# A graph network kernel on one Trainium2 core: the eighth edge tile of every group by columns, 52 on VectorE and 76 on ScalarE

## The chip, the cores and the metric

One core of one Trainium2 chip. The metric is the device time of one execution in microseconds (us). The kernel before has a median of 5463.7 us over 3 runs, from 5463.6 to 5465.64.

## What is computed

The graph has 12,500 nodes with 64 features and 200,000 edges (`src`, `dst`), sorted by target. Two graph convolutions come first, then an edge network, which is the part that the change touches:

```python
h = relu(layernorm(x))
x = x + relu(gcn(relu(gcn(h, W1, b1)), W2, b2))     # two passes over the edges
h = relu(layernorm(x))
# third pass, with the nodes' own loops added to the edges
edge_features = concat([h[src], h[dst]], axis=-1)   # 64 + 64
m = relu(edge_features @ eW1 + eb1)                 # 128 wide
agg = segment_sum(m @ eW2 + eb2, dst, N)
out = x + agg / max(counts, 1)
```

## The kernel before, in words

**Tiles.** The sorted edges are cut into G = 196 groups of 1024 edges, eight tiles of 128 edges each. Since the edges are sorted, the targets of one group lie in a window of 128 nodes, so that the sum over a group is a product with a one-hot matrix of 128 columns, added into a resident sum at the group's base. The program makes four passes over the groups: degrees, first convolution, second convolution, and the edge pass. Each pass is a loop whose body holds eight groups written out, one for each of SLOTS = 8 gather buffers (`for_groups`, line 295); from group 184 on, the groups are written out with no loop. Below, a *round* is one execution of that body, eight groups.

**The edge pass.** The product of `[h[src], h[dst]]` with eW1 is split: a source table h·eW1[0:64] and a target table h·eW1[64:128] + eb1 lie in HBM. For each group g:

- POOL gathers the source rows of each tile from the source table, one indirect DMA for each tile (`gather_group`, line 609; the count of tiles is `pool_tiles`).
- SyncE loads the window of the target table (`b_win`) and the targets' places in the window, copied to all partitions (`rel_bc`).
- DVE (VectorE) makes the one-hot matrix `onehot_t` from `rel_bc` (`make_onehot_t`, line 978).
- PE (TensorE) expands the window's rows to edges, eight products of `onehot_t` with `b_win` into `ps_e` (`expand`, line 1461).
- DVE adds the gathered rows: `hidden = ps_e + gath` (`add_messages`, line 989), and copies the next indices of that buffer for POOL (line 835), which lets POOL gather eight groups ahead.
- ACT (ScalarE) takes the relu (`relu_messages`, lines 1243 and 1245).
- PE sums the messages into the window with the second one-hot matrix (`sum_group`, line 1349), which DVE made (line 816), and DVE adds the result to the resident sum (`add_window`, line 832).

**The tile by columns.** In the groups of seven of the eight buffers, the eighth tile is not gathered by POOL. Instead the columns h[src] of its 128 edges are copied, one instruction of four bytes a partition for each edge, out of the transposed h that lies in `acc`, into `edge_cols` (a part of `spare`). DVE copies the first EDGE_DVE of them (line 866), ACT the rest (line 1137). Each copy takes its address from a register, and the registers are loaded up to VALUES = 16 at a time (`load_addresses`, line 350). PE then adds `edge_cols`ᵀ·eW1[0:64] to the eighth tile of `ps_e` (line 1466), and ACT takes the relu of that tile from `ps_e` (line 1243). The groups of the last buffer (FULL_SLOT = 7) have all eight tiles gathered by POOL.

**The order of the work.** It is written out by hand. The body of group g is, on DVE: `onehot_t` of group g + 2, the sum's window of group g, `onehot` of g + 2, the first 16 columns of g + 4, `add_messages` of g + 2, the other columns of g + 4. On PE: the sum of group g, then the expansion of g + 2, whose last product waits for the columns of both engines. On ACT: the relu of group g, then its columns of g + 4. Since buffer 7 has no columns, the body of buffer 3 copies none, on DVE and on ACT. Between bodies, small pieces of work for the output run once a round (`finish` on DVE in the body of buffer 3, lines 1029 and 1034; `stage_for_output` on ACT, line 1122; a product on PE, line 1332), in 22 of the rounds, from group 16 on.

```python
def has_columns(p, g, s):
    return not (p == "edge" and s == FULL_SLOT) and not (isinstance(g, int) and g >= G - 1)
```

Of the kernel before, what the change touches and what calls it, by code (L numbers as in the profile page):

```python
# [21 lines left out]
SLOTS = 8  # L22
# [8 lines left out]
COL_TILE = GT - 1  # L31
COL_BUFS = 4
VALUES = 16
EDGE_DVE, EDGE_FIRST = 48, VALUES
EDGE_AHEAD = 4
FULL_SLOT = SLOTS - 1
OUT_BUFS = 3
COL_AHEAD = 3
HALF = SLOTS // 2
# [6 lines left out]
def gnn_program(nc, x, src, dst, w1, b1, w2, b2, ew1, eb1, ew2, eb2, out):  # L46
# [6 lines left out]
    G = -(-E // GE)  # L53
# [36 lines left out]

    def has_columns(p, g, s):

        return not (p == "edge" and s == FULL_SLOT) and not (isinstance(g, int) and g >= G - 1)

    def pool_tiles(p, g, s):

        return COL_TILE if has_columns(p, g, s) else tiles(g)

    def pool_count(p, g, s):

        return uses(g, s, SLOTS) * (16 * (COL_TILE if has_columns(p, 0, s) else GT)) + 16 * pool_tiles(p, g, s)
# [9 lines left out]
    def index_half(p, s):  # L111

        return PASSES.index(p) * HALVES - HALVES + s // HALF

    def uses(g, s, ring):

        return g // ring if isinstance(g, int) else (g - s % ring) // ring

    with ExitStack() as ctx:
# [228 lines left out]
        def load_addresses(eng, row, base=U_BASE):  # L348

            _, values = nc.values_load_multi_w_load_instructions(  # L350
                row, engines=[eng.engine], min_val=base, max_val=base + 4 * (N - 1),
                skip_runtime_bounds_check_because="sources are nodes, at most N - 1")
            return [nc.s_assert_within(v - base, 0, 4 * (N - 1), skip_runtime_bounds_check_because=
                                       "sources are nodes, at most N - 1") for v in values]
# [14 lines left out]
        def column_steps(eng, copy, p, first, end, copied):  # L369

            for g in range(COL_AHEAD):
                copy_columns(eng, copy, p, g, g, first, end, copied)

            def step(g, s):
                if has_columns(p, g + COL_AHEAD, s):
                    copy_columns(eng, copy, p, g + COL_AHEAD, (s + COL_AHEAD) % SLOTS, first, end, copied)
            return step

        def copy_edge_columns(eng, copy, g, s, first, end, copied=None):

            if not has_columns("edge", g, s):
                return
            half = index_half("edge", s)
            eng.wait_ge(col_idx_loaded[half % 2], (half // 2 + uses(g, s, SLOTS)) * 16 + 16)
            if not (isinstance(g, int) and g < COL_BUFS):
                eng.wait_ge(expanded, g - COL_BUFS + 3)
            eng.sem_inc(any_turn, 1)
            out = edge_cols[:, s % COL_BUFS, :].bitcast(U8)
            for e in range(first, end, VALUES):
                row = edge_idx[0:1, half % 2, s % HALF, e:min(e + VALUES, end)]  # L390
                for j, node in enumerate(load_addresses(eng, row, H_BASE)):
                    last = copy(out[:, 4 * (e + j):4 * (e + j) + 4], h_bytes[:, bass.ds(node, 4)])
            if copied is not None:
                last.then_inc(copied, 2 if s + 1 == FULL_SLOT else 1)

        def load_bases(eng, g):

# [256 lines left out]
        def _(dve):  # L654
# [326 lines left out]
            def edge_columns(g, s):  # L981
                copy_edge_columns(dve, take_column, g, s, 0, EDGE_FIRST)
                copy_edge_columns(dve, take_column, g, s, EDGE_FIRST, EDGE_DVE, cols_by_dve)
# [26 lines left out]
            def edge_group(g, s):  # L1010
                two_ahead = not isinstance(g, int) or g + 2 < G
                if two_ahead:
                    make_onehot_t(g + 2, (s + 2) % SLOTS)
                add_window("edge", g, s, H)
                if two_ahead:
                    make_onehot("edge", g + 2, s % 2)
                later = (g + EDGE_AHEAD, (s + EDGE_AHEAD) % SLOTS)
                has_later = not isinstance(g, int) or g + EDGE_AHEAD < G
                if has_later:
                    copy_edge_columns(dve, take_column, *later, 0, EDGE_FIRST)  # L1020
                if two_ahead:
                    add_messages(g + 2, (s + 2) % SLOTS)
                if has_later:
                    copy_edge_columns(dve, take_column, *later, EDGE_FIRST, EDGE_DVE, cols_by_dve)
# [497 lines left out]
```

## Time and profile before

| | |
|---|---|
| median of 3 runs | 5463.7 us |
| profiled execution, its time / its span | 5466.27 us / 5464.5 us |
| busy over the span: PE, DVE, ACT, POOL | 54%, 67%, 85%, 73% |
| indirect gathers of the edge pass on POOL | 1392, mean 984 ns |
| column copies of the edge pass: ACT / DVE | 13680, 1364.9 us busy / 8208, 567.3 us busy |
| mean granted TensorE clock | 0.679 of full speed |

A group of instructions has a busy time and a mean duration; copies of ACT and DVE overlap their neighbours, so the busy time divided by the count is what one of them adds, 0.100 us on ACT and 0.069 us on DVE. Register loads, branches and semaphores are not counted as busy: they show as idle time that ended by "issue", or in the chain of waits as DVEq, ACTq or POOLq. Each product of the program is two matmuls in the trace (float32), so an expansion shows as 16. "PEclk" is the granted TensorE clock as a share of full speed, 1.0 being 2.4 GHz and 0.5 being 1.2 GHz.

### The profile page before, as it was taken

To read this page: it belongs to the slowest core of one execution; us is meant where nothing else is said; L and a number is where in the kernel's file an instruction comes from. 1 tells how busy PE (TensorE), PEld (TensorE's weight loads), DVE (VectorE), ACT (ScalarE), POOL (GpSimd) and SP (SyncE) were. 2 spreads that over 40 slices of the span, in tenths; PEclk is the share of its full clock that TensorE was granted. 3 is DMA by queue.
4 is the path that set the end of the run, shared out by engine and by line. 5 is a ranking of instruction groups with operands and counts; after the bars stand their busy time and mean duration, and the time that the engine had idled before them with its cause. 6 is when DMAs were issued, how large, how long until landed. Compare 5 with 4: busy or idle time off the path is not lost.

```text
span 5464.5 us, 135262 instructions
## 1 busy us (share of the span) xinstructions
PE 2958.4 (54%) x16218; PEld 2622.2 (48%) x16219; DVE 3639.7 (67%) x33240; ACT 4644.7 (85%) x43064; POOL 3983.6 (73%) x4245
## 2 busy tenths in 40 slices
PE   4454444444444544445555545466666666666665
PEld 3344444444434434444444444465666655555655
DVE  5576666666666467777777666645777776666665
ACT  4898888888888699999999888848999998888886
POOL 2577777777777677777777777756777777777776
PEclk9665665555555565655555665657888888888788
DMA  2211111111111111111111111132333333333333
GB/s 53 45 29 30 30 30 30 30 30 30 30 30 30 28 28 31 34 34 34 34 34 34 34 34 34 34 96 74 96 94 94 96 93 93 92 92 92 91 89 85
DMA packets 296868, 290.61 MB, mean 53 GB/s; under 512 B 152771, under 2 KB 204211, under 8 KB 295496
## 3 DMA queue, kind: packets, MB, share of 16 engines
q0 software_dynamic: 132096, 181.14, 13.8%
q1 hardware_dynamic: 162622, 100.89, 6.7%
q14 instruction: 954, 7.82, 0.5%
q8 instruction: 28, 0.46, 0.0%
q10 hardware_dynamic: 1168, 0.30, 0.0%
HBM read 253.79 MB, written 28.25 MB: 52 GB/s over the span
## 4 chain that ended last, share of the span: by engine, by line
POOL 47%; issue 20%; ACT 14%; PE 7%; DVE 6%; DVEq 2%; ACTq 2%; DMA 1%; POOLq 0%; SPq 0%
POOL gath L609 47%; ACT hidden L1137 9%; ACT spare L1137 3%; PE ps_e L1461 3%; DVE spare L866 2%; DVEq L350 2%; ACTq L350 1%; PE ps_a L1349 1%; DVE hidden L866 1%; DVE onehot_t L978 1%; PE ps_e L1466 1%; DMA gath<-source_table,idx 1%; PE ps_z L1477 1%; DMA target_table<-hidden 0%; ACT acc L1132 0%
## 5 line engine op out<-in xcount | busy, mean ns | idle before, releaser
L609 POOL DMA_INDIRECT gath<-conv_table,idx x2736 | 2584.6, 945 | 882.3 <-issue 829.0
L1137 ACT ACTIVATE hidden<-acc 64x4 uint8 x28080 | 2763.5, 187 | 250.3 <-issue 238.0
L866 DVE TENSOR_REDUCE hidden<-acc 64x4 uint8 x21840 | 1589.4, 165 | 789.5 <-issue 785.3
L1349 PE MATMUL ps_a<-onehot,gath 128*64 128x128 f32 x5472 | 1233.5, 416 | 1494.0 <-DMA gath<-conv_table,idx 1046.5
L1349 PEld LDWEIGHTS ps_a<-onehot,gath 128*64 128x64 f32 x5472 | 1091.3, 222 | 1558.7 <-issue 929.8
L609 POOL DMA_INDIRECT gath<-source_table,idx x1392 | 1369.2, 984 | 474.1 <-issue 415.1
L1137 ACT ACTIVATE spare<-acc 64x4 uint8 x13680 | 1364.9, 190 | 35.7 <-issue 33.7
L1461 PE MATMUL ps_e<-b_win,onehot_t 128*128 128x128 f32 x3126 | 552.8, 349 | 545.7 <-DVE onehot_t L978 545.0
L816 DVE TENSOR_TENSOR onehot<-ps_a,rel_col 128x1024 f32<-128x1024 f32 x588 | 714.5, 1215 | 123.9 <-issue 115.4
L1461 PEld LDWEIGHTS ps_e<-b_win,onehot_t 128*128 128x128 f32 x3126 | 510.9, 256 | 581.6 <-issue 305.0
L866 DVE TENSOR_REDUCE spare<-acc 64x4 uint8 x8208 | 567.3, 139 | 159.4 <-issue 155.8
L1349 PE MATMUL ps_a<-onehot,hidden 128*128 128x128 f32 x3126 | 467.7, 311 | 73.0 <-ACT hidden L1245 72.9
L1349 PEld LDWEIGHTS ps_a<-onehot,hidden 128*128 128x128 f32 x3126 | 434.6, 222 | 99.3 <-ACT hidden L1245 79.9
L989 DVE TENSOR_TENSOR hidden<-ps_e,gath 128x896 f32<-128x896 f32 x196 | 216.5, 1104 | 302.6 <-PE ps_e L1466 184.7
L832 DVE TENSOR_TENSOR acc<-ps_a,acc 64x128 f32 x392 | 108.7, 277 | 183.7 <-PE ps_a L1349 183.2
L1349 PE MATMUL ps_a<-onehot,b_win 128*64 128x128 f32 x780 | 228.0, 392 | 0.0
L1146 ACT ACTIVATE b_win<-ps_e 128x64 f32<-128x64 f32 x390 | 85.2, 218 | 131.2 <-issue 73.4
L1245 ACT ACTIVATE hidden<-hidden 128x896 f32<-128x896 f32 x196 | 185.9, 948 | 3.1 <-DVE hidden L989 3.1
L978 DVE TENSOR_SCALAR onehot_t<-rel_bc,pidx 128x1024 f32<-128x1024 bf16 x196 | 146.4, 747 | 59.9 <-issue 59.9
L1243 ACT ACTIVATE hidden<-ps_e 128x128 f32<-128x128 f32 x171 | 44.6, 261 | 151.3 <-DVE hidden L989 118.2
L1349 PEld LDWEIGHTS ps_a<-onehot,b_win 128*64 128x64 f32 x780 | 162.7, 218 | 0.0
L1368 PE MATMUL ps_e<-ident,hidden 64*128 64x64 f32 x390 | 131.8, 338 | 19.4 <-ACT hidden L1137 19.4
(139 smaller groups left out, 1657.0 us busy)
## 6 DMA issues: line engine op xcount, KB each, us to landing
rel_bc<-relative_targets_bf SPq DMA_DIRECT2D x196, 256.0 KB
gath<-conv_table,idx POOLq DMA_INDIRECT x2736, 2.4
gath<-source_table,idx POOLq DMA_INDIRECT x1392
b_win<-target_table SPq DMA_DIRECT2D x196, 64.0 KB
source_table<-onehot_t SPq DMA_DIRECT2D x25, 256.0 KB, 2.3
target_table<-hidden SPq DMA_DIRECT2D x25, 256.0 KB, 2.5
conv_table<-xt_sb SPq DMA_DIRECT2D x5, 640.0 KB, 7.7
conv_table<-xt_sb SPq DMA_DIRECT2D x25, 128.0 KB, 2.0
```

The source lines that it names most:

```text
L350: _, values = nc.values_load_multi_w_load_instructions(row, engines=[eng.engine], min_val=base, max_val=base + 4 * (N - 1), skip_runtime_b ...
L609: pool.indirect_dma_start(out=gath[:, s, c, 0:width], out_offset=None, in_=table, in_offset=bass.IndirectOffsetOnAxis(ap=idx[:, s, c:c + 1 ...
L816: dve.tensor_tensor(onehot[:, k, 0:n, :], ps_iota[:, k, :].unsqueeze(1).to_broadcast([P, n, W]), rel_col[:, bass.ds(g * GT, n)].unsqueeze( ...
L832: dve.tensor_tensor(window, ps_a[0:rows, k, 0:W], window, ALU.add).then_inc(added[p], 1)
L866: return dve.tensor_reduce(out.unsqueeze(2), col.unsqueeze(2), AX_X, ALU.max)
L978: dve.tensor_scalar(onehot_t[:, k, :], rel_bc[:, k, :], pidx[:, 0:1], None, ALU.is_equal).then_inc(onehot_t_ready, 1)
L989: dve.tensor_tensor(hidden[:, k, 0:n, :], ps_e[:, k, 0:n * H].rearrange("p (c f) -> p c f", f=H), gath[:, s, 0:n, :], ALU.add).then_inc(me ...
L1137: return act.activation(out, col, ACT.Copy)
L1245: act.activation(rows, rows, ACT.Relu).then_inc(hidden_ready, 1)
L1349: last = pe.matmul(ps_a[0:lhs.shape[1], k, 0:W], lhs, onehot[:, k, c, :], start=(c == 0), stop=(c == n - 1))
L1368: pe.transpose(ps_e[0:BY_COLS, k, 0:D], cols[:, column_buffer(p, s, COL_BUFS), 0:BY_COLS], ident[D:2 * D, D:2 * D]).then_inc(cols_turned, 1)
L1461: last = pe.matmul(ps_e[:, k, c * H:(c + 1) * H], onehot_t[:, k, c * P:(c + 1) * P], b_win[:, k, :], start=True, stop=not by_columns)
```

## The change

The restriction to seven of the eight buffers falls: every group but the last takes its eighth tile by columns. The share of DVE goes from 48 to 52 columns, that of ACT from 80 to 76. The semaphore's double step, which stood for the group without columns, becomes a single one.

```diff
-EDGE_DVE, EDGE_FIRST = 48, VALUES
+EDGE_DVE, EDGE_FIRST = 52, VALUES
 EDGE_AHEAD = 4
-FULL_SLOT = SLOTS - 1
...
     def has_columns(p, g, s):
 
-        return not (p == "edge" and s == FULL_SLOT) and not (isinstance(g, int) and g >= G - 1)
+        return not (isinstance(g, int) and g >= G - 1)
...
             if copied is not None:
-                last.then_inc(copied, 2 if s + 1 == FULL_SLOT else 1)
+                last.then_inc(copied, 1)
```

On DVE, the body of buffer 3 before, from the messages of the next group but one to the output's piece (`hidden`: the messages; `idx`: indices for POOL; `spare<-spare`: the output's piece):

```order
L989 TENSOR_TENSOR hidden<-ps_e,gath 128x896
L835 ISA
L835 COPY idx<-src_col 128x8
L300 COMPARE_AND_BRANCH
L1027 ISA
L1028 REGISTER_ALU
L1029 TENSOR_TENSOR spare<-spare,eb_bc 128x256
```

The same place now (`spare<-acc` are the column copies, `TENSOR_LOAD` loads their addresses):

```order
L988 TENSOR_TENSOR hidden<-ps_e,gath 128x896
L834 ISA
L834 COPY idx<-src_col 128x8
L349 TENSOR_LOAD rel_rows_b
L865 TENSOR_REDUCE spare<-acc 64x4 x16
L349 TENSOR_LOAD rel_rows_b
L865 TENSOR_REDUCE spare<-acc 64x4 x16
L349 TENSOR_LOAD rel_rows_b
L865 TENSOR_REDUCE spare<-acc 64x4 x4
L299 COMPARE_AND_BRANCH
L1026 ISA
L1027 REGISTER_ALU
```

The body has 36 copies behind the messages where it had none, and another 16 stand ahead of them; in all other bodies only the load and the block of 4 are new.

On POOL, the end of the loop's body before, the gathers of buffers 6 and 7:

```order
L609 DMA gath<-source_table,idx 128x128 x7
L615 REGISTER_ALU
L609 DMA gath<-source_table,idx 128x128 x8
L296 REGISTER_ALU
L296 COMPARE_AND_BRANCH
L609 DMA gath<-source_table,idx 128x128 x81
```

And now:

```order
L608 DMA gath<-source_table,idx 128x128 x7
L614 REGISTER_ALU
L608 DMA gath<-source_table,idx 128x128 x7
L295 REGISTER_ALU
L295 COMPARE_AND_BRANCH
L608 DMA gath<-source_table,idx 128x128 x80
```

A round has 56 gathers where it had 57, and the groups behind the loop 80 where they had 81: 24 fewer over the pass.

## Rows read from the trace of the kernel before

**Rows 1.** Chain of waits, 3734 to 3928 us, shares by line.

```profile
by line: ACT spare L1137 78.9%; ACT hidden L1245 9.0%; ACTq L350 7.1%; issue 3.0%; ACT hidden L1243 1.6%; ACT chunk_sums L1122 0.3%; ACTq L387 0.1%; ACTq L293 0.1%; ACTq L1250 0.0%; ACTq L1122 0.0%; ACTq L296 0.0%; ACTq L386 0.0%
```

**Rows 2.** Chain of waits, 4073.46 to 4415 us (five rounds).

```profile
by line: PE ps_e L1461 31.7%; DVE spare L866 21.4%; issue 17.5%; DVEq L350 11.6%; DVE onehot_t L978 6.0%; PE ps_e L1466 5.7%; DVE hidden L989 1.1%; PE ps_a L1349 1.0%; DVE spare L1034 0.6%; PE ps_z L1332 0.6%; DVEq L398 0.5%; DVEq L387 0.5%
```

**Rows 3.** Chain of waits, 4550 to 5360 us.

```profile
by line: POOL gath L609 64.8%; issue 22.9%; DMA gath<-source_table,idx 3.0%; PE ps_e L1461 3.0%; DVE spare L866 1.8%; DVEq L350 1.8%; DVE onehot_t L978 0.7%; PE ps_e L1466 0.6%; PE ps_a L1349 0.4%; PE ps_z L1332 0.2%; POOLq L615 0.2%; DVE h
```

**Rows 4.** Busy us of PE, PEld, DVE, ACT, POOL; clock; DMA.

```profile
4073.00:4415.00 342.00, 228.73 (x1390) 209.35 (x1390) 249.52 (x1906) 320.86 (x2887) 260.95 (x266) 0.82 0.35 95
```

**Rows 5.** Timeline, DVE, one round: start us, us, what, idle ahead.

```profile
4073.46 0.75 DVE L978 TENSOR_SCALAR onehot_t<-rel_bc,pidx 128x1024 f32<-128x1024 bf16 x1 [2.41 <-issue]
...
4086.83 1.09 DVE L989 TENSOR_TENSOR hidden<-ps_e,gath 128x896 f32<-128x896 f32 x1 [0.21 <-PE ps_e L1466]
...
4089.91 1.10 DVE L866 TENSOR_REDUCE spare<-acc 64x4 uint8 x16 [0.52 <-issue]
4090.93 0.73 DVE L978 TENSOR_SCALAR onehot_t<-rel_bc,pidx 128x1024 f32<-128x1024 bf16 x1
...
4103.06 1.09 DVE L989 TENSOR_TENSOR hidden<-ps_e,gath 128x896 f32<-128x896 f32 x1 [1.05 <-PE ps_e L1466]
...
4104.13 0.43 DVE L1029 TENSOR_TENSOR spare<-spare,eb_bc 128x256 f32<-128x256 f32 x1
...
4105.50 0.74 DVE L978 TENSOR_SCALAR onehot_t<-rel_bc,pidx 128x1024 f32<-128x1024 bf16 x1
```

**Rows 6.** Timeline, PE, the same round.

```profile
4084.33 2.05 PE L1461 MATMUL ps_e<-b_win,onehot_t 128*128 128x128 f32 x16 [3.03 <-DVE onehot_t L978]
...
4106.52 2.02 PE L1461 MATMUL ps_e<-b_win,onehot_t 128*128 128x128 f32 x16 [1.51 <-DVE onehot_t L978]
...
4113.89 3.61 PE L1461 MATMUL ps_e<-b_win,onehot_t 128*128 128x128 f32 x16 [2.95 <-DVE onehot_t L978]
```

**Rows 7.** Pieces of the chain there: start us, us, what.

```profile
4081.18 0.07 DVEq L350
...
4081.69 0.51 issue
...
4105.41 0.35 DVEq L398
```

**Rows 8.** Groups by line, five rounds, DVE then PE.

```profile
L866 DVE TENSOR_REDUCE spare<-acc 64x4 uint8 x1680 | 116.1, 139 | 32.2 <-issue 31.6
L1461 PE MATMUL ps_e<-b_win,onehot_t 128*128 128x128 f32 x640 | 110.2, 343 | 103.7 <-DVE onehot_t L978 103.6
L1466 PE MATMUL ps_e<-wab_sb,spare 64*128 64x128 f32 x70 | 21.4, 395 | 0.0
```

**Rows 9.** Timeline, ACT.

```profile
3734.17 0.94 ACT L1245 ACTIVATE hidden<-hidden 128x896 f32<-128x896 f32 x1
...
3743.19 0.25 ACT L1243 ACTIVATE hidden<-ps_e 128x128 f32<-128x128 f32 x1
...
3752.25 0.26 ACT L1243 ACTIVATE hidden<-ps_e 128x128 f32<-128x128 f32 x1
...
3996.91 0.94 ACT L1245 ACTIVATE hidden<-hidden 128x896 f32<-128x896 f32 x1
...
4096.36 0.28 ACT L1243 ACTIVATE hidden<-ps_e 128x128 f32<-128x128 f32 x1 [1.49 <-DVE hidden L989]
...
5428.26 0.94 ACT L1245 ACTIVATE hidden<-hidden 128x896 f32<-128x896 f32 x1
```

**Rows 10.** POOL from 3740 us on: its group, its first gather.

```profile
L609 POOL DMA_INDIRECT gath<-source_table,idx x1321 | 1301.7, 985 | 420.7 <-issue 394.3 <-DVE idx L835 26.4
...
3743.82 0.95 POOL L609 DMA_INDIRECT gath<-source_table,idx  x1 [18.43 <-DVE idx L835]
```

**Rows 11.** Timeline, DVE, the end of the pass.

```profile
5445.16 1.09 DVE L989 TENSOR_TENSOR hidden<-ps_e,gath 128x896 f32<-128x896 f32 x1 [6.00 <-DMA gath<-source_table,idx]
```

## The prediction

> **What bounds the kernel now.** The change touches the edge pass alone, so I read the end of the trace, from about 3730 us on, and asked first which engine the others wait for. The chain of waits gives three answers for three stretches. From 3734 to 3928 us ACT's column copies are 78.9% of it [rows 1]. From 4073 to 4415 us it runs through PE's expansion, DVE's column copies, DVE's register loads and `onehot_t`, with no ACT and no POOL in it [rows 2]. From 4550 to 5360 us POOL's gathers are 64.8% [rows 3].
>
> The second stretch tells most, for there ACT is the busiest engine by far (320.9 of 342 us, DVE 249.5) [rows 4] and yet sets nothing. What turns is a loop of two engines. DVE makes `onehot_t` of a group; PE can expand only then, and waits for it 103.6 us in five rounds [rows 8]; DVE adds the messages only when PE is through, and its next `onehot_t` stands behind its column copies. DVE looks idle for a quarter of the time because it waits for PE and for its own register loads. A round of this loop takes (4415 − 4073.46) / 5 = 68.3 us.
>
> POOL issues without a stop once it has started: 1321 gathers take 1301.7 us of work and 420.7 − 18.4 us of pauses [rows 10], 1.290 us each, so 57 of them take 73.5 us. Early on, the loop is quicker than POOL and lives on gathers made up to eight groups ahead; from about 4450 us on the stock is used up, and POOL's 73.5 us hold. The change lowers POOL's 73.5 and adds to the other three engines, so the question is whether the loop's 68.3 stays below POOL's round.
>
> **What the change does to each.**
>
> *POOL.* 24 gathers fewer, a round of 56 × 1.290 = 72.2 us. If POOL alone counted, 24 × 1.290 = 31 us would be won.
>
> *ACT.* 8 × 76 − 7 × 80 = 48 copies more in a round at 0.10 us (a group with its 80 copies and its relu is 3752.25 − 3743.19 = 9.06 us [rows 9]), that is 4.8; another relu of one tile, less the tile that the other relu loses, 0.1. Together 4.9 us a round. The wait of 1.49 for DVE [rows 9], which followed the body without copies, goes where it occurs.
>
> *DVE, the load and the block of 4 in each body.* The copies take 116.1 / 1680 = 0.069 us each [rows 8], 8 × 4 × 0.069 = 2.2 us a round, straight on the loop. The load of 4 addresses: a load of 16 begins at 4081.18 and its block can start only 0.51 after the block before it ended, at 4081.69 [rows 7], so it spans some 1.02 us and has a head start of 0.51. The nearest row with four values, the load of bases, takes 0.35 [rows 7]. That is less than the head start, so I take 0. The bounds are 0 and the price of a load of 16, 8 × 0.51 = 4.1 us a round.
>
> *DVE, the body of buffer 3.* With copies it is 4090.93 − 4086.83 = 4.10 us from the add to the next `onehot_t` [rows 5]. Without, it is 4105.50 − 4103.06 = 2.44, of which the output's piece is 4105.50 − 4104.13 = 1.37 [rows 5], which leaves 1.07. The change adds 4.10 − 1.07 = 3.0 us a round. Its first 16 copies stand ahead of the add, where DVE idles 1.05 us for PE [rows 5]; they need 16 × 0.069 + some 0.2, so 0 to 0.3 shows, and I take 0, since PE will be no quicker there.
>
> *PE.* A round has one more product with the columns. It sits between the expansion and DVE's add, on the loop: 21.4 / 35 = 0.6 us [rows 8]. Then the clock. The expansions average 110.2 / 40 = 2.76 us [rows 8]; single ones are 2.0 at 2.4 GHz and 3.6 where 1.2 GHz is granted for most of them, or lie between. The one behind the short body takes 2.02 after only 1.51 us of idle, one behind a full body 3.61 after 2.95, though another full one keeps 2.05 after 3.03 [rows 6]. The change makes the short body long. I price this by giving the two expansions behind it the mean: 2 × (2.76 − 2.04) = 1.4 us. Bounds: 0, and all eight at 3.61, 8 × (3.61 − 2.76) = 6.8. The Trainium skill (TensorE: Matmul & The Clock Gate, "Part 1: The HAM clock gate") says that PE's idle state is the throttled one and that activity releases the throttle; by that rule a more even, longer idle works against this change. The trace agrees only in part, as the 2.05 after 3.03 shows.
>
> The loop's round: 68.3 + 2.2 + 3.0 + 0.6 + 1.4 = **75.5 us**, above POOL's new 72.2 and above its old 73.5. The gathers saved are then covered by a loop that cannot use them.
>
> **The sum.** From the relu of group 0 (3734.17) to that of group 32 (3996.91) [rows 9] ACT leads: 4 × 4.9 = 20, and 2 more as the loop takes over at its new pace, 22. From there to the relu of group 192 (5428.26) [rows 9] are 20 rounds, 1431.4 us. Now: 20 × 75.5 less the one return of the loop that the last of them lacks (2.4, [rows 5]) = 1507.6, so +76. At the end DVE waits 6.00 us for a gather [rows 11]; with gathers long landed about 5 of it go (bounds 0 and 6). 22 + 76 − 5 = +93. The profiled execution takes 5466.3, which gives 5559; it lies 2.6 above the median of the runs, so against the median the forecast is 5463.7 + 93 = **5556 us** (rounded down).
>
> **Rivals.**
>
> 1. *POOL still sets the pace; faster.* The price is the 31 us of POOL: 5432.7. It decides if the loop's round stays under 72.2, for which nearly all of the 7.2 us that I add would have to be hidden. For it: POOL is the chain for the longest stretch [rows 3]. Against it: the loop is already at 68.3, it had only some 5 us of slack in those rounds, and the copies added on DVE (5.2 us) lie on it with no wait ahead of them.
>
> 2. *ACT sets the pace; slower, but less.* If PE keeps its clock and part of DVE's additions hides, what is left is ACT: 8 × (9.06 − 0.40) = 69.3, the output's copy 0.6, and the return of the loop, for which DVE's row of 2.4 is the upper end: about 72.2, level with POOL; two engines level with each other cost some tenths, 72.6. Then 20 × 72.6 − 2.4 − 1431.4 = +18, with 20 ahead and −3 behind: +35, 5499. For it: ACT's busy share [rows 4]. Against it: ACT is not in the chain of that stretch at all [rows 2]. The Trainium skill (Perfetto Trace Analysis, "Identifying the Most-Contended Engine") names the engine of highest occupancy as the bottleneck; by that rule ACT decides already, and this would be the result. The trace speaks against it in this stretch [rows 2, 4].
>
> 3. *PE falls to 1.2 GHz more often, or the load of 4 is not hidden; slower by more.* Half of the way to the clock's bound is (6.8 − 1.4) / 2 = 2.7 us a round, 20 × 2.7 = 54: 5610. The load at its bound gives 20 × 4.1 = 82: 5638.
>
> 4. *They cancel.* ACT's loss at the start is made good, and the later rounds stay at 73.5: about 5463. It takes a loop's round of 73.5 less the gain at the end, a narrow place to land. That the change does not do what it says is excluded by the order of the instructions: 56 gathers in the loop's body, and copies in the body of buffer 3.
>
> **How the numbers follow.** Forecast 0.70, rival 1 0.05, rival 2 0.12, rival 3 0.10, rival 4 0.03. The range goes from 5495, which takes in rival 2 at its own value, to 5605, which takes in half of the distance to rival 3; outside lie rivals 1 and 4, the lower side of rival 2 and most of rival 3, just under 0.2. About 0.2% (11 us) is what a measurement of this kernel can tell from no change. Faster by more: rival 1, 0.05. Within: rival 4, and a corner of rival 2, 0.04. Slower: 0.91.
>
> **What would show it.** Right: the chain of waits between 4550 and 5360 us has DVE's copies and PE's expansion in place of POOL's gathers, DVE no longer waits for gathers, POOL waits for DVE's index copy (line 834 there) in each round, and rounds take 75 to 76 us. The load of 4 is right if the block of 4 follows the block of 16 with no pause; the clock's term if the eight expansions of a round average about 2.95 us. Wrong: rounds at 72 to 73 us with ACT in the chain (rival 2), or POOL without a wait to the end (rival 1). The forecast falls if the loop's time from add to `onehot_t` in the body of buffer 3 stays near 2.4 us.

## The result, and the profile after

The changed kernel takes 5547.6 us (median of 4 runs, 5532.6 to 5553.3), the kernel before beside it 5463.65: a ratio of 1.0153 (95% interval 1.0135 to 1.0171), 84 us slower. The prediction was 5556 us and a range of 5495 to 5605. The profiled execution has a span of 5551.4 us where it had 5464.5.

The chain of waits of the changed kernel from 4550 to 5360 us, the stretch in which POOL's gathers were 64.8% of it before [rows 3]:

```profile
by line: PE ps_e L1460 30.6%; DVE spare L865 24.2%; issue 16.4%; DVEq L349 10.6%; DVE onehot_t L977 7.2%; PE ps_e L1465 6.2%; DVE hidden L988 0.9%; DVE spare L1028 0.6%; DVE spare L1033 0.6%; DVEq L386 0.5%; DVEq L397 0.5%; DVE onehot L815 
```

No gather is in it. It is the loop of PE's expansion, DVE's copies, DVE's register loads and `onehot_t`, in the same order of shares as in the earlier stretch of the kernel before [rows 2]. The waits of POOL and of DVE in the same 810 us (who waited for whom: us in total, times, longest):

```profile
POOL gath L608 <- DVE idx L834: 51.3, 47, 4.3
...
DVE hidden L988 <- PE ps_e L1465: 112.9, 79, 2.5
DVE spare L865 <- issue: 69.5, 177, 0.5
```

POOL, which waited 4.0 us for DVE in this stretch before, now waits 51.3 us, 47 times, for DVE to free a buffer's indices. DVE has no row of a wait for a gather at all. Its group from 3740 us on, to compare with [rows 10]:

```profile
L608 POOL DMA_INDIRECT gath<-source_table,idx x1298 | 1274.5, 982 | 489.3 <-issue 377.3 <-DVE idx L834 111.9
```

The work per gather is as before; the wait for DVE has gone from 26.4 to 111.9 us.

DVE's timeline in one round (start us, us, what, idle ahead), to compare with [rows 5]:

```profile
4105.08 0.75 DVE L977 TENSOR_SCALAR onehot_t<-rel_bc,pidx 128x1024 f32<-128x1024 bf16 x1 [3.04 <-issue]
...
4119.72 1.09 DVE L988 TENSOR_TENSOR hidden<-ps_e,gath 128x896 f32<-128x896 f32 x1 [1.81 <-PE ps_e L1465]
...
4121.17 1.10 DVE L865 TENSOR_REDUCE spare<-acc 64x4 uint8 x16 [0.28 <-issue]
4122.79 1.36 DVE L865 TENSOR_REDUCE spare<-acc 64x4 uint8 x20 [0.52 <-issue]
4124.08 0.74 DVE L977 TENSOR_SCALAR onehot_t<-rel_bc,pidx 128x1024 f32<-128x1024 bf16 x1
...
4136.30 1.09 DVE L988 TENSOR_TENSOR hidden<-ps_e,gath 128x896 f32<-128x896 f32 x1
...
4140.71 0.43 DVE L1028 TENSOR_TENSOR spare<-spare,eb_bc 128x256 f32<-128x256 f32 x1
...
4142.07 0.74 DVE L977 TENSOR_SCALAR onehot_t<-rel_bc,pidx 128x1024 f32<-128x1024 bf16 x1
```

An ordinary body takes 4124.08 − 4119.72 = 4.36 us from the add to the next `onehot_t`, where it took 4.10. The block of 16 and the block of 4 stand there as one entry of 20 copies with no pause between them: the load of 4 addresses is hidden. The body of buffer 3 takes 4142.07 − 4136.30 = 5.77 us where it took 2.44. The round begins after 3.04 us of idle, where it was 2.41.

The groups of five rounds, from 4105.08 to 4485.17 us, DVE first, then PE, to compare with [rows 8]:

```profile
L865 DVE TENSOR_REDUCE spare<-acc 64x4 uint8 x2080 | 143.3, 139 | 35.5 <-issue 33.7
...
L1460 PE MATMUL ps_e<-b_win,onehot_t 128*128 128x128 f32 x640 | 119.2, 362 | 139.1 <-DVE onehot_t L977 139.1
...
L1465 PE MATMUL ps_e<-wab_sb,spare 64*128 64x128 f32 x80 | 26.4, 422 | 0.0
```

A round takes 380.09 / 5 = 76.0 us. An expansion takes 2.98 us where it took 2.76, and there are 80 matmuls with the columns where there were 70.

The relus that mark the stretches, groups 0, 32 and 192, to compare with [rows 9]:

```profile
3731.77 0.94 ACT L1244 ACTIVATE hidden<-hidden 128x896 f32<-128x896 f32 x1
...
4014.29 0.94 ACT L1244 ACTIVATE hidden<-hidden 128x896 f32<-128x896 f32 x1
...
5523.99 0.94 ACT L1244 ACTIVATE hidden<-hidden 128x896 f32<-128x896 f32 x1
```

| stretch | before | after | change | predicted |
|---|---|---|---|---|
| up to the relu of group 0 | 3734.2 | 3731.8 | −2.4 | not priced |
| group 0 to 32 | 262.7 | 282.5 | +19.8 | +22 |
| group 32 to 192 | 1431.4 | 1509.7 | +78.3 | +76 |
| from there to the end of the span | 36.2 | 27.4 | −8.8 | −5 |
| sum | | | +86.9 | +93 |

The prediction had ACT lead up to group 32. The chain of the changed kernel from 3808 to 4014 us, in that stretch, is already the loop of DVE and PE, with no ACT in it:

```profile
by line: PE ps_e L1460 30.8%; DVE spare L865 25.1%; issue 15.0%; DVEq L349 11.7%; DVE onehot_t L977 7.4%; PE ps_e L1465 6.3%; DVE hidden L988 1.0%; DVEq L397 0.6%; DVEq L386 0.6%; DVE spare L1028 0.4%; DVE spare L1033 0.4%; DVEq L987 0.2%; 
```

### The profile page after: what moved, and what is told of

It is laid out like the page before. It is cut to its first block, busy times and chain, and to the rows that moved or that the text cites. A ratio compares the mean times of both kernels' runs of the same rounds, so it can differ in the third digit from the quotient of the medians.

```text
span 5551.4 us, 138936 instructions
## 1 busy us (share of the span) xinstructions
PE 3003.3 (54%) x16266; PEld 2652.0 (48%) x16267; DVE 3771.9 (68%) x35172; ACT 4758.9 (86%) x44228; POOL 3953.3 (71%) x4221
## 4 chain that ended last, share of the span: by engine, by line
POOL 33%; issue 18%; PE 15%; DVE 14%; ACT 12%; DVEq 5%; ACTq 2%; DMA 1%; POOLq 0%; SPq 0%
POOL gath L608 33%; ACT hidden L1136 10%; PE ps_e L1460 10%; DVE spare L865 8%; DVEq L349 4%; DVE onehot_t L977 2%; PE ps_e L1465 2%; ACTq L349 1%; PE ps_a L1348 1%; DVE hidden L865 1%; ACT spare L1136 1%; PE ps_z L1476 1%; ACT acc L1131 1%; DMA target_table<-hidden 0%; PE ps_z L1331 0%
## 5 line engine op out<-in xcount | busy, mean ns | idle before, releaser
L1348 PE MATMUL ps_a<-onehot,gath 128*64 128x128 f32 x5472 | 1246.9, 419 | 1481.3 <-DMA gath<-conv_table,idx 1040.7
L608 POOL DMA_INDIRECT gath<-source_table,idx x1368 | 1340.9, 980 | 543.4 <-issue 398.1
L1136 ACT ACTIVATE spare<-acc 64x4 uint8 x14820 | 1470.2, 190 | 33.0 <-issue 25.0
L1460 PE MATMUL ps_e<-b_win,onehot_t 128*128 128x128 f32 x3126 | 570.8, 357 | 643.7 <-DVE onehot_t L977 643.5
L1460 PEld LDWEIGHTS ps_e<-b_win,onehot_t 128*128 128x128 f32 x3126 | 524.6, 262 | 679.7 <-issue 389.0
L865 DVE TENSOR_REDUCE spare<-acc 64x4 uint8 x10140 | 698.2, 139 | 174.3 <-issue 165.5
L1348 PEld LDWEIGHTS ps_a<-onehot,hidden 128*128 128x128 f32 x3126 | 421.7, 217 | 59.9 <-ACT hidden L1244 31.9
L1145 ACT ACTIVATE b_win<-ps_e 128x64 f32<-128x64 f32 x390 | 85.2, 218 | 133.9 <-issue 78.6
L1367 PE MATMUL ps_e<-ident,hidden 64*128 64x64 f32 x390 | 132.4, 340 | 19.4 <-ACT hidden L1136 19.4
```

Source lines behind the costliest of these rows:

```text
L608: pool.indirect_dma_start(out=gath[:, s, c, 0:width], out_offset=None, in_=table, in_offset=bass.IndirectOffsetOnAxis(ap=idx[:, s, c:c + 1 ...
L865: return dve.tensor_reduce(out.unsqueeze(2), col.unsqueeze(2), AX_X, ALU.max)
L1136: return act.activation(out, col, ACT.Copy)
L1348: last = pe.matmul(ps_a[0:lhs.shape[1], k, 0:W], lhs, onehot[:, k, c, :], start=(c == 0), stop=(c == n - 1))
L1367: pe.transpose(ps_e[0:BY_COLS, k, 0:D], cols[:, column_buffer(p, s, COL_BUFS), 0:BY_COLS], ident[D:2 * D, D:2 * D]).then_inc(cols_turned, 1)
L1460: last = pe.matmul(ps_e[:, k, c * H:(c + 1) * H], onehot_t[:, k, c * P:(c + 1) * P], b_win[:, k, :], start=True, stop=not by_columns)
```

## The experiments

The theory: in the changed kernel the loop of DVE and PE sets the pace, at 76 us a round; in the kernel before it was POOL, once the gathers made ahead were used up. The rivals: ACT sets the pace; the total of DVE's work counts, wherever it stands; PE's clock is no part of it. Twelve kernels were run. Below, a round is the mean over the same 152 groups of each profile (rounds 4 to 22), taken as the time between successive `onehot_t` of the same buffer, and so are its parts: from `onehot_t` to the start of the expansion, PE's expansion and product, and DVE from the add to the next `onehot_t`. The kernel before, measured again beside each series, had 5463.5 to 5466.6 us.

| kernel | median us | round | PE | DVE, add to `onehot_t` |
|---|---|---|---|---|
| before | 5463.7 | 71.6 | 26.8 | 34.5 |
| changed | 5547.6 | 76.0 | 28.6 | 39.6 |
| split_alone | 5499.3 | 74.0 | 27.0 | 38.9 |
| split_shift16 | 5463.7 | 71.9 | 26.9 | 37.0 |
| split_shift32 | 5465.5 | 71.9 | 27.4 | 36.6 |
| all_groups_alone | 5537.9 | 74.6 | 23.7 | 36.8 |
| act_fewer | 5560.8 | 75.9 | 28.5 | 39.6 |
| first32 | 5436.4 | 70.3 | 22.2 | 23.6 |
| before_first32 | 5476.1 | 72.1 | 25.1 | 22.3 |
| load16 | 5757.3 | 84.3 | 31.1 | 45.1 |
| product_twice | 5631.4 | 78.6 | 31.0 | 39.7 |
| dve_skips_one | 5510.7 | 73.6 | 26.5 | 39.0 |
| dve_skips_shift16 | 5497.5 | 72.6 | 26.8 | 36.8 |
| pe_filler | 5439.8 | 70.1 | 19.4 | 39.5 |

### Is it ACT? Fewer copies on ACT

```diff
-                copy_edge_columns(act, take_column, g, s, EDGE_DVE, P, cols_by_act)
+                copy_edge_columns(act, take_column, g, s, EDGE_DVE,
+                                  P if isinstance(g, int) and g < COL_BUFS else P - 32, cols_by_act)
```

> The changed kernel with 32 of ScalarE's 76 copies left out in every group from the fourth on (the last 32 edges of the eighth tile then use columns of an earlier group, so the output differs). ScalarE loses 256 copies, 25.6 us, of a round. Theory (VectorE and TensorE's loop sets the pace): no more than 15 us faster than the changed kernel, 5533 to 5550, rounds still about 75 to 76 us. Rival (ScalarE sets the pace): down to GpSimd's 72.2 us a round at once, 5440 to 5460.

Measured: 5560.8 us, ratio to the kernel before 1.0181 (1.0164 to 1.0198). 256 of ACT's 608 copies of a round are gone, and nothing is won; the chain in the late stretch is the same loop:

```profile
by line: PE ps_e L1461 30.7%; DVE spare L865 24.1%; issue 16.5%; DVEq L349 10.5%; DVE onehot_t L977 7.4%; PE ps_e L1466 6.3%; DVE hidden L988 1.0%; DVE spare L1028 0.6%; DVE spare L1033 0.6%; DVEq L386 0.5%; DVEq L397 0.5%; PE ps_a L1349 0.
```

ACT doesn't set the pace of the changed kernel. The round is the same within 0.1 us. That the median is 13 us above the changed kernel's was not expected, and its cause is open; the spans of the two profiled executions, 5556.2 and 5551.4 us, differ by 5.

### The two halves of the change

`split_alone` is the kernel before with `EDGE_DVE` at 52, `all_groups_alone` the changed kernel with it at 48.

```diff
-EDGE_DVE, EDGE_FIRST = 52, VALUES
+EDGE_DVE, EDGE_FIRST = 48, VALUES
```

> The changed kernel with the old split: every group by columns, 48 by VectorE and 80 by ScalarE. Theory: the loop's round falls by 8 x 0.25 = 2.0 us to about 74, but ScalarE's own round rises by 3.2 us to 8 x 9.06 + 2.7 = 75.2, so the two come level and the time stays near that of the changed kernel: 5535 to 5560. If VectorE and TensorE alone counted: 24 x 2.0 = 48 us faster than the changed kernel, 5500. If ScalarE had been the pace all along: 24 x 3.2 = 77 us slower, 5625.

Measured: 5537.9 us, 1.0136 (1.0119 to 1.0153), within the expected 5535 to 5560. Now the chain of the late stretch is ACT's:

```profile
by line: ACT spare L1136 78.8%; ACT hidden L1244 7.9%; ACTq L349 6.6%; issue 4.0%; ACT hidden L1242 1.7%; ACT chunk_sums L1121 0.7%; ACTq L295 0.1%; ACTq L1249 0.1%; ACTq L1121 0.1%; ACTq L386 0.1%
```

So the split of 48 and 80 has ACT for its bound at 74.6 us a round, the split of 52 and 76 has the loop at 76.0. Neither reaches POOL's 72.2, and shifting columns between the two engines only trades one for the other. The expectation had the loop level with ACT at about 74, which is not what happened: PE's part is 23.7 us, 4.9 less than in the changed kernel, and the loop waits for ACT.

> The kernel before with the new split alone: 52 columns by VectorE and 76 by ScalarE, still seven of eight groups. Theory (the loop of VectorE and TensorE sets the pace of the changed kernel, GpSimd's gathers set that of the kernel before): the loop gains 7 x 0.28 = 2.0 us a round, 68.3 to 70.3, still below the 73.5 of 57 gathers, so the time stays that of the kernel before, 5464 within 6 us; only the stretch in which gathers limit begins later. Rival (ScalarE sets the pace): 28 copies fewer a round, 2.8 us x 24 = 67 us faster, 5397. If every copy on VectorE counted from the start: 2.0 x 24 = 48 us slower, 5512.

Measured: 5499.3 us, 1.0066 (1.0049 to 1.0083): none of the three values, and nearest to the 5512 of every copy on DVE counting from the start. The blocks of 4 cost what they should, but the first `onehot_t` of a round comes after 5.30 us of idle where the kernel before had 2.41 [rows 5]:

```profile
4087.95 0.75 DVE L978 TENSOR_SCALAR onehot_t<-rel_bc,pidx 128x1024 f32<-128x1024 bf16 x1 [5.30 <-issue]
```

DVE returns to the head of its loop there. From the add to `onehot_t` across the return it takes 10.1 us in the mean, where the kernel before takes 6.7. To tell whether it is the loop's length or its place, the same loop was put 16 and 32 instructions later, by tiny memsets ahead of it:

```diff
             dve.sem_inc(out_stored, 16)
+            for j in range(16):
+                dve.memset(lo_hot[:, 0, 0, 2 * j:2 * j + 2], 0.0)
             for_groups(dve, edge_group, {3: lambda c, g: finish(c, 0)})
```

> The kernel of split_alone (seven of eight groups, 52 and 76) with 16 tiny memsets of an unused tile on VectorE ahead of the loop of the edge pass: the loop's instructions are the same, they only lie 16 places later. In split_alone VectorE's return of the loop took 10.0 to 10.4 us from the add to onehot_t where the kernel before took 6.7, and this is what made it slower. 
> As split_shift16 with 32 memsets. Theory (place): the return's cost differs from 10.2 us here or in split_shift16, or in both. Rival (length or contents): 10.2 in both, 5499.

Measured: 5463.7 us, 1.0001 (0.9991 to 1.0011), and 5465.5, 1.0005 (0.9995 to 1.0014). The return in `split_shift16`:

```profile
4088.59 0.75 DVE L978 TENSOR_SCALAR onehot_t<-rel_bc,pidx 128x1024 f32<-128x1024 bf16 x1 [2.87 <-issue]
```

The 5.30 us are 2.87, and the split alone costs nothing, as the theory had it. The changed kernel's own return, 3.04, is on the cheap side.

### Where DVE's copies stand

```diff
-EDGE_DVE, EDGE_FIRST = 52, VALUES
+EDGE_DVE, EDGE_FIRST = 52, 2 * VALUES
```

> The changed kernel with 32 in place of 16 of VectorE's 52 copies ahead of its add of the messages, beside TensorE's expansion; no instruction more or less. Theory: the block of 16 and its pause (1.6 us) leave the stretch from the add to the next onehot_t (4.35 to 2.75 us) and fall into VectorE's idle time for the expansion (1.4 us in the mean); the loop gains 6 to 9 us a round and ends below GpSimd's 72.2 and ScalarE's 72.3 us, which then set 72.5 to 73: 5480 to 5500. Rival (ScalarE already sets the pace): no change, 5548. Rival (it is VectorE's total work that counts, wherever it stands): no change, 5548.

Measured: 5436.4 us, 0.9952 (0.9935 to 0.9969) of the kernel before, 111 us less than the changed kernel, with the same instructions, and below the 5480 to 5500 that were expected. DVE's timeline in one body:

```profile
4098.57 1.10 DVE L865 TENSOR_REDUCE spare<-acc 64x4 uint8 x16
4100.19 1.11 DVE L865 TENSOR_REDUCE spare<-acc 64x4 uint8 x16 [0.52 <-issue]
4101.22 1.07 DVE L988 TENSOR_TENSOR hidden<-ps_e,gath 128x896 f32<-128x896 f32 x1
...
4102.30 1.36 DVE L865 TENSOR_REDUCE spare<-acc 64x4 uint8 x20
4103.58 0.74 DVE L977 TENSOR_SCALAR onehot_t<-rel_bc,pidx 128x1024 f32<-128x1024 bf16 x1
```

The second block of 16, with its 0.52 us of pause, now stands before the add, in what was idle time; the add follows at once, and `onehot_t` comes 4103.58 − 4101.22 = 2.36 us after it, where it was 4.36. DVE's part of the round falls by 39.6 − 23.6 = 16.0 us, and PE's by 28.6 − 22.2 = 6.4, with the same products. So it is not the sum of DVE's work that counts, but what stands between the add and the next `onehot_t`. The late stretch:

```profile
by line: ACT spare L1136 78.5%; ACT hidden L1244 8.5%; ACTq L349 6.9%; issue 3.4%; ACT hidden L1242 1.8%; ACT chunk_sums L1121 0.8%; ACTq L386 0.1%; ACTq L295 0.1%
```

ACT is the bound at 70.3 us a round, 2 us less than I had put its own round at, and POOL is at its own end too: its group from 3740 us on is

```profile
L608 POOL DMA_INDIRECT gath<-source_table,idx x1298 | 1275.9, 983 | 416.1 <-issue 382.2 <-DVE idx L834 33.9
```

which is 33.9 us of wait for DVE, 20.8 of it at the start, and then work nearly without a stop to the end. POOL's 72 us a round exceed ACT's 70.3, but the gathers it makes ahead at the start cover the difference to the end of the pass.

The same edit on the kernel before:

> The kernel before with 32 in place of 16 of VectorE's 48 columns ahead of its add. Theory: the loop gets quicker (about 61 us a round), but GpSimd's 57 gathers of 1.29 us hold the later rounds at 73.5 whatever the loop does, so the time stays that of the kernel before, 5464 within 6 us. If the loop limits the kernel before: 20 to 60 us faster.

Measured: 5476.1 us, 1.0017 (1.0007 to 1.0026), where the kernel before beside it had 5466.4. No gain, as expected, and some 10 us slower, which was not. The late stretch, and POOL's group:

```profile
by line: POOL gath L609 72.5%; issue 23.6%; DMA gath<-source_table,idx 2.5%; DVEq L350 0.9%; POOLq L615 0.3%; POOLq L296 0.1%; POOLq L616 0.1%; DVE hidden L989 0.1%; DVEq L387 0.0%; DVEq L988 0.0%
...
L609 POOL DMA_INDIRECT gath<-source_table,idx x1321 | 1308.4, 990 | 422.7 <-issue 395.7 <-DVE idx L835 27.0
```

POOL's gathers are 72.5% of the chain. The 10 us come with them: they take 1308.4 us in place of 1301.7 [rows 10], and the first after the buffers' first use starts at 3747.43 in place of 3743.82. Why they take longer is open.

### The prices of the single terms

**The load of addresses.** The load ahead of the block of 4 is made 16 wide, and 4 of its values are used:

```diff
-                row = edge_idx[0:1, half % 2, s % HALF, e:min(e + VALUES, end)]
-                for j, node in enumerate(load_addresses(eng, row, H_BASE)):
+                row = edge_idx[0:1, half % 2, s % HALF, e:min(e + VALUES, end) if end > EDGE_DVE else e + VALUES]
+                for j, node in enumerate(load_addresses(eng, row, H_BASE)[0:min(VALUES, end - e)]):
```

> The changed kernel with VectorE's address load ahead of its block of 4 columns made as wide as the others (16 addresses, 4 of them used). Theory: the load of 4 is hidden behind the tail of the block before it, a load of 16 spans some 1.02 us and shows 0.51 of it; 8 x 0.51 = 4.1 us a round, 24 rounds: 90 us or more slower than the changed kernel, about 5640 (the pause costs PE's clock something too). If loads are not on the path: no change, 5548.

Measured: 5757.3 us, 1.0533 (1.0515 to 1.0550), 210 us slower than the changed kernel, twice what was expected. One body:

```profile
4158.33 1.10 DVE L865 TENSOR_REDUCE spare<-acc 64x4 uint8 x16 [0.52 <-issue]
4160.32 0.34 DVE L865 TENSOR_REDUCE spare<-acc 64x4 uint8 x4 [0.88 <-issue]
4160.59 0.73 DVE L977 TENSOR_SCALAR onehot_t<-rel_bc,pidx 128x1024 f32<-128x1024 bf16 x1
```

The block of 4, which followed without a pause, has one of 0.88 us here, and in the mean an ordinary body takes 4.97 us in place of 4.36. DVE's part of the round grows by 45.1 − 39.6 = 5.5 us, not 4.1. PE's part grows by 31.1 − 28.6 = 2.5 without a single instruction more: from 4550 to 5360 us PE's wait for `onehot_t` ahead of an expansion is 331.5 us in 77 waits, 4.3 each, where the changed kernel has 298.6 in 84, 3.6 each, and over the 152 groups an expansion takes 3.30 us in place of 2.98. The rest of 0.3 lies between `onehot_t` and the expansion.

**PE's product** is made twice (the first time as well without `stop`):

```diff
-                    last = pe.matmul(ps_e[:, k, COL_TILE * H:], edge_cols[:, s % COL_BUFS, :], wab_sb[:, 0, :],
-                                     start=False, stop=True)
+                    for stop in (False, True):
+                        last = pe.matmul(ps_e[:, k, COL_TILE * H:], edge_cols[:, s % COL_BUFS, :],
+                                         wab_sb[:, 0, :], start=False, stop=stop)
```

> The changed kernel with TensorE's product of the columns made twice in every group (its result is added twice, so the output differs). Theory: it stands between the expansion and VectorE's add, on the loop: 8 x 0.5 to 0.6 us a round, 24 rounds, 100 to 115 us slower than the changed kernel, 5645 to 5665, less if the higher activity raises TensorE's clock. If TensorE is not on the loop: no change, 5548.

Measured: 5631.4 us, 1.0306 (1.0289 to 1.0323), 84 us more than the changed kernel, less than the 100 to 115 expected. The product is on the loop. PE's part of the round grows by 2.4 us, that is 0.3 us for each added product and not 0.5 to 0.6.

**The body of buffer 3.** DVE copies nothing for the groups of buffer 7 while the loop runs:

```diff
-            if not has_columns("edge", g, s):
+            dve_part = first < EDGE_DVE
+            if not has_columns("edge", g, s) or dve_part and s == SLOTS - 1 and not isinstance(g, int):
                 return
...
-                last.then_inc(copied, 1)
+                last.then_inc(copied, 2 if dve_part and s == SLOTS - 2 and not isinstance(g, int) else 1)
```

> The changed kernel in which VectorE copies none of its 52 columns for the groups of the last buffer while the loop runs (ScalarE copies its 76; the output differs for those edges). It takes the body of buffer 3 back to what it was on VectorE. Theory: the stretch from the add to the next onehot_t there goes from 5.77 to 2.43 us, and the two expansions behind it get the full clock back, together 3.3 to 5 us a round: 71 to 72.5, which is level with ScalarE and GpSimd: 5440 to 5475. If what counted were the blocks of 4 in all groups: 0.28 of 2.2 us, at most 10 us faster, 5540.

Measured: 5510.7 us, 1.0085 (1.0068 to 1.0101): 37 us less, where 73 to 108 were expected. The body fell to 2.44 us as expected; but DVE's instructions in the loop are now those of `split_alone`, and so is the return, 10.2 us. Hence the last run:

> The kernel of dve_skips_one with the 16 memsets of split_shift16 ahead of the loop. In dve_skips_one the body of buffer 3 fell to 2.43 us as expected, but the return of the loop went from 7.2 to 10.2 us and took most of it back. Theory: with the return at about 7 us the loop's round falls from 76 to 70 to 71.5 (3.3 us of copies, 1 to 2 of TensorE's clock), level with ScalarE and under GpSimd: 5435 to 5455. Rival (the body of buffer 3 is worth little by itself): 5500 or more.

Measured: 5497.5 us, 1.0059 (1.0042 to 1.0076), 50 us less than the changed kernel. That is outside the expected 5435 to 5455 and within 3 us of the value of the rival, by which the body of buffer 3 is worth little by itself. The return is 7.6 us and DVE's part 36.8. PE's part is 26.8 us, 1.8 less than in the changed kernel, as expected; but 1.0 us shows between `onehot_t` and the expansion, and DVE gives 2.8 and not 3.3.

The mean hides two stretches. From 3878 to 4300 us ACT's copies (`spare`, line 1139 here) are 72.3% of the chain and a round takes 70.4 us, as expected; from 4520 to 5330 us the loop of DVE and PE is the chain and a round takes 73.5. DVE's part is nearly the same, 36.5 and 36.7 us, but PE's goes from 22.4 to 28.8. PE's groups (`ps_a`: the sum), first the early stretch, then the late one:

```profile
L1351 PE MATMUL ps_a<-onehot,hidden 128*128 128x128 f32 x771 | 134.8, 346 | 116.5 <-ACT hidden L1247 116.5
L1463 PE MATMUL ps_e<-b_win,onehot_t 128*128 128x128 f32 x768 | 112.6, 308 | 34.6 <-DVE onehot_t L978 34.6
...
L1463 PE MATMUL ps_e<-b_win,onehot_t 128*128 128x128 f32 x1408 | 266.2, 366 | 275.2 <-DVE onehot_t L978 274.9
L1351 PE MATMUL ps_a<-onehot,hidden 128*128 128x128 f32 x1408 | 208.3, 308 | 0.0
```

While ACT leads, PE's idle time stands mostly ahead of the sum, which is then slow, and the expansions are quick. Once the loop leads, PE's idle time stands ahead of the expansion, on the loop, and it is the expansions that are slow. So the same instructions run at either pace, and the copies of the one body are worth 50 us of the 84 when taken back alone. What made the kernel go from one to the other at about 4370 us is open.

**PE's clock.** Six products of constants in the time in which PE waits for `onehot_t`:

```diff
                 sum_group("edge", g, s, lambda c: hidden[:, s % 2, c, :], [(hidden_ready, g + 1)])
+                for c in range(6):
+                    pe.matmul(ps_z[:, 1, 0:W], ident[:, :], iota_w[:, :], start=True, stop=True)
```

> The changed kernel with six more products of the constants ident and iota_w on TensorE between each group's sum and the next expansion, into an unused bank; nobody reads them, and they lie in the 3 us or so in which TensorE waits for onehot_t. Theory (TensorE's granted clock is a part of the loop's round): with TensorE kept busy the eight expansions and products of a round fall from 28.5 us toward 8 x 2.5 = 20, the loop from 76 to 68 to 70, below GpSimd and ScalarE: 5440 to 5480. Rival (the clock does not count, or the fillers delay the expansions as much as they speed them): 5548 or slower.

Measured: 5439.8 us (10 runs, 5430.3 to 5499.2), 0.9981 (0.9949 to 1.0012) of the kernel before, 108 us less than the changed kernel. PE's timeline:

```profile
4085.61 2.02 PE L1460 MATMUL ps_e<-b_win,onehot_t 128*128 128x128 f32 x16 [0.46 <-DVE onehot_t L977]
4087.56 0.48 PE L1465 MATMUL ps_e<-wab_sb,spare 64*128 64x128 f32 x2
...
4091.34 1.50 PE L1483 MATMUL ps_z<-iota_w,ident 128*128 128x128 f32 x12
4093.56 2.05 PE L1460 MATMUL ps_e<-b_win,onehot_t 128*128 128x128 f32 x16 [0.71 <-DVE onehot_t L977]
```

In the group shown the filler ends 0.7 us before `onehot_t` comes. All the expansions of the 152 groups take 1.95 to 2.05 us. The busy time of PE, PEld, DVE, ACT and POOL from 4550 to 5360 us, then the granted clock, the DMA share and GB/s; first the changed kernel, then this one, then load16:

```profile
4550.00:5360.00 810.00, 513.80 (x2984) 467.88 (x2985) 589.36 (x4902) 736.58 (x6679) 585.23 (x599) 0.81 0.33 88
```

```profile
4550.00:5360.00 810.00, 612.34 (x4333) 572.37 (x4333) 638.46 (x5322) 787.98 (x7222) 619.20 (x627) 0.90 0.36 93
```

```profile
4550.00:5360.00 810.00, 478.48 (x2710) 436.69 (x2708) 538.69 (x4449) 671.23 (x6034) 530.37 (x542) 0.80 0.30 79
```

The granted clock is 0.81, 0.90 with the filler, and 0.80 with the longer pause. With the filler PE's part of a round falls from 28.6 to 19.4 us. So about a third of PE's part of the loop was the clock; the loop then falls below POOL and ACT, and what had been 76 us is 70.1. The chain of the late stretch is POOL's again:

```profile
by line: POOL gath L608 57.9%; issue 20.0%; ACT spare L1136 12.2%; ACT hidden L1244 1.5%; PE ps_e L1460 1.4%; DVE spare L865 1.3%; ACTq L349 1.3%; PE ps_a L1348 1.2%; DVEq L349 0.6%; PE ps_z L1483 0.6%; ACT hidden L1242 0.3%; PE ps_e L1465 
```

## Why the prediction was right, point by point

**The bound.** The loop of DVE and PE, seen in one stretch of the kernel before [rows 2], does set the pace of the changed kernel, in both chains shown, from 3808 to 4014 and from 4550 to 5360 us. Shown by these, by POOL's waits, and by `act_fewer`, `first32` and `pe_filler`, which leave the pace or take it away as the loop has it.

**The stretch up to group 32.** This step missed, and its number was luck. The prediction had ACT lead there and added 4 × 4.9 = 20 us for its copies, and 2 for the loop. The 19.8 us measured are the loop's: it took over by 3808 us and not at the end of the stretch.

**POOL.** Its saving of 31 us could not be used, as predicted. `first32` has it: 5436.4 beside the 5432.7 that rival 1 gave.

**DVE's terms.** Predicted 2.2 for the blocks of 4 and 3.0 for the body of buffer 3, together 5.2; measured 39.6 − 34.5 = 5.1. The body of buffer 3 went from 2.44 to 5.77, 3.3 with its block of 4, as predicted. The load of 4 is hidden, as predicted; its upper bound, 4.1 us a round, was too low by half: `load16` shows 8.3 for the round, 5.5 on DVE and 2.5 through PE. The return of the loop, not priced, cost 0.5 more (6.7 to 7.3), of which 0.3 is the block of 4 ahead of it; `split_alone` shows that it could have cost 3 us more in another place of the loop.

**PE's terms.** Predicted 0.6 for the eighth product and 1.4 for the clock. In the five rounds of each profile the two groups together went from (110.2 + 21.4) / 5 = 26.3 to (119.2 + 26.4) / 5 = 29.1, that is 2.8 in place of 2.0. By the same rows the expansions took 1.8 of it, and the products 1.0. The term of the clock was estimated at two expansions that lose their full clock; over groups 26 to 177 the expansion just behind the long body went from 2.02 to 3.53 us and the one ahead of it from 2.29 to 2.43, while the second one behind it, which was priced to get slower too, went from 3.59 to 2.64. Of the others some got slower and some faster. The size was near in these five rounds, but not for the reason given: that was luck. The term also left out where PE's idle time stands, which `dve_skips_shift16` and `all_groups_alone` show to count.

**The sum.** 76.0 us a round where 75.5 were predicted. The stretch of groups 32 to 192 is within 2.3 us. The end gave back 8.8 in place of 5, the start 2.4 that I had not priced: together with the smaller loss at the start of the pass they make the total 6 us less than predicted.

**The rivals.** Rival 1 needed the loop to stay under 72.2; it was at 76.0. Rival 2 put ACT's own round at about 72.2, with the upper end for its return; `first32` shows ACT alone at 70.3, so that it was priced too high by 2 us a round. The Trainium skill's rule for it (Perfetto Trace Analysis, "Identifying the Most-Contended Engine", the engine of highest occupancy is the bottleneck) holds in `all_groups_alone` and `first32`, not in the changed kernel, where ACT is the busiest engine (736.6 of 810 us) and 256 of its 608 copies of a round can go without effect. Rival 3's mechanism, longer idle and slower expansions, is real, as `load16` shows, but not at this change's size. The Trainium skill's rule on the clock gate (TensorE: Matmul & The Clock Gate, "Part 1: The HAM clock gate": activity releases the throttle) agrees with `pe_filler`, 0.81 to 0.90 with expansions of 1.95 to 2.05 us throughout.

## What to carry to other kernels

When two engines hand work to each other within every step, look for the piece that stands between one's receipt and its next hand-over: here 0.26 us of copies a group, one long body, one more product and PE's slower expansions cost 84 us. With 16 of DVE's copies a group placed before the receipt, in the wait, the changed kernel was 27 us faster than the kernel before. Busy shares don't show such a loop; the chain of waits of a stretch does, and a stretch in which the future bound already holds shows its pace before the change is made. A saving on the engine that paces the kernel is worth only the distance to the next one's round, so work out the round of every engine and every loop first.

## What was not expected of the hardware

**The return of a loop depends on where the loop lies.** The same DVE loop takes 5.30 us of idle at its head in `split_alone` and 2.87 us when 16 small instructions stand ahead of it; over the pass that is 36 us (5499.3 against 5463.7). 32 instructions do the same. Why the one place is dear is open.

**PE's idle time is paid again by the matmuls behind it.** 5.5 us a round more of DVE's time made PE's part 2.5 us longer, with the same matmuls (`load16`); and useless matmuls in the waiting time made a kernel 108 us faster (`pe_filler`). It is not the amount of idle time alone: in `dve_skips_shift16` a matmul of the expansion takes 308 ns in the mean while most of the idle time stands ahead of the sum, and 366 once it stands ahead of the expansion, while those of the sum go from 346 to 308. The mean granted clock of a stretch does not tell this: it is 0.78 from 4550 to 5360 us in `all_groups_alone`, with expansions of 2.53 us, and 0.81 in the changed kernel, with 2.98. The runs of `pe_filler` spread more than the others', from 5430.3 to 5499.2.
